# Stage boundaries of a macaron kernel: semaphores from zero, one barrier, constants loaded in the first router, and the mixer's last result in halves

## The edit

Only the router's semaphores still get a start value; in the other stages they start at zero, nothing is added to them, and the barrier of `start` is left out. `load_consts` runs no block of its own: the router issues the two first constants behind its first load of `x`, POOL writes the epsilons there, and PE and ACT wait for what they need. In `top_tokens` the wide iota is written by ACT behind the search and no longer by POOL at the start. The mixer's last sequence has its statistics, norm, transposes, copies and logits in two halves of four tiles, and DVE reads the logits of the sequence before it between the halves of the norm.

```diff
     def start(self):
         for n, sem in enumerate(self.from_start):
             engines[n % len(engines)].sem_inc(sem, START)
-        self.nc.all_engine_barrier()
+        if self.from_start:
+            self.nc.all_engine_barrier()
...
 (router)
             def _(sp):
...
                         sp.dma_start(xs[:, k], xv[:, at:at + G, :]).then_inc(x_loaded[k], 16)
+                        if i == 0 and k == 0:
+                            for view, array in late.first:
+                                sp.dma_start(view, array).then_inc(first_loaded, 16)
...
             def _(pool):
+                for n, value in enumerate((LN_EPS, RMS_EPS, LN_EPS * RMS_EPS)):
+                    pool.memset(late.eps[:, n:n + 1], value).then_inc(eps_ready, 1)
...
             def _(act):
+                act.wait_ge(eps_ready, 3)
...
             def _(pe):
+                pe.wait_ge(first_loaded, 16 * len(late.first))
...
 (top_tokens; likewise experts' neighbours and the mixer: N.sem(n) becomes N.sem(n, 0), START + n becomes n)
-            @block.gpsimd
-            def _(pool):
-                pool.tensor_copy(iota_wide, bc(c["iota128"], 2, [P, P, HOT_T])).then_inc(iota_ready, 1)
-                pool.wait_ge(iota_ready, START + 1)
...
                     act.activation(signs[:, 2 * HALF:3 * HALF], src[:, HALF:2 * HALF], ACT.Sign, bias=bound[:, 3:4], scale=-1.0,
                                    accum_out=cnt_s[:, 1:2]).then_inc(signs_counted, 1)
-                act.wait_ge(prob_stored, START + 16)
+                act.copy(iota_wide, bc(c["iota128"], 2, [P, P, HOT_T])).then_inc(iota_ready, 1)
+                act.wait_ge(iota_ready, 1)
+                act.wait_ge(prob_stored, 16)
...
 (mixer)
+        def dve_last(dve, ch):
+
+            b = BATCH - 1
+            on(dve, "out_ready", b + 1)
+            for its in tiles_of:
+                for t in range(its.start, its.stop):
+                    last = dve.bn_stats(stats[:, t, :], xin[b % 2][:, t, :])
+                ch.link(dve, last)
+                for t in range(its.start, its.stop):
+                    last = dve.bn_aggr(mv_o[:, t, :], stats[:, t, :])
+                last.then_inc(S["var_o_ready"], 1)
+            on(dve, "onT_done", b)
+            dve.wait_ge(on_stored, b * 16)
+            for n, its in enumerate(tiles_of):
+                on(dve, "sd_o_ready", b + n + 1)
+                ch.link(dve, dve.reciprocal(sd_o[:, its], sd_o[:, its]))
+                for t in range(its.start, its.stop):
+                    last = dve.tensor_scalar(on_rows[:, t, :], xin[b % 2][:, t, :], mv_o[:, t, 0:1], sd_o[:, t:t + 1], ALU.subtract, ALU.mult)
+                last.then_inc(S["on_ready"], 1)
+                if n == 0:
+                    dve_logits(dve, b - 1)
+            dve_logits(dve, b)
...
             dve_out(dve, back)
-            dve_logits(dve, back - 1)
+            if back + 1 < BATCH:
+                dve_logits(dve, back - 1)
...
                 act.preload_act_table_set("sqrt_and_others")
-                act_sd_o(act, BATCH - 1)
-                act_onT(act, BATCH - 1)
+                for n, its in enumerate(tiles_of):
+                    on(act, "var_o_ready", BATCH + n)
+                    if n == 0:
+                        on(act, "on_ready", BATCH - 1)
+                    act.activation(sd_o[:, its], mv_o[:, its, 1], ACT.Sqrt, bias=c["ln_eps"]).then_inc(S["sd_o_ready"], 1)
+                for n, sl in enumerate(halves):
+                    on(act, "onT_done", BATCH + n)
+                    on(act, "lg_done", BATCH - 1)
+                    act.copy(onT[:, sl], psC[:, sl]).then_inc(S["onT_ready"], 1)
...
-                pe_onT(pe, BATCH - 1)
-                pe_logits(pe, BATCH - 1)
+                on(pe, "gu_ready", 6 * BATCH)
+                on(pe, "onT_ready", BATCH - 1)
+                for n, its in enumerate(tiles_of):
+                    on(pe, "on_ready", BATCH + n)
+                    for t in range(its.start, its.stop):
+                        last = pe.transpose(psC[:, tile(t)], on_rows[:, t, :], c["ident"])
+                    last.then_inc(S["onT_done"], 1)
+                on(pe, "lg_read", BATCH - 1)
+                for n, its in enumerate(tiles_of):
+                    on(pe, "onT_ready", BATCH + n)
+                    for t in range(its.start, its.stop):
+                        last = pe.matmul(psD[:, t * EXPERTS:(t + 1) * EXPERTS], onT[:, tile(t)], c["Ws"], start=True, stop=True)
+                last.then_inc(S["lg_done"], 1)
...
 (load_consts)
-    N.start()
-    with nc.Block() as block:
-        @block.sync
-        def _(sp):
-            for n in first:
-                sp.dma_start(views[n][:], arrays[n]).then_inc(loaded, 16)
-            sp.wait_ge(loaded, START + 16 * len(first))
...
```

More of the change, by code:

```diff
@@ L41, with __init__ @@
 class Chain:
-    def __init__(self, sem, per_turn=0):
-        self.sem, self.per_turn, self.turn, self.n = sem, per_turn, 0, 0
+    def __init__(self, sem, per_turn=0, first=START):
+        self.sem, self.per_turn, self.turn, self.n, self.first = sem, per_turn, 0, 0, first
     def start(self, turn):
@@ L55, in wait @@
     def wait(self, eng, n=None):
-        eng.wait_ge(self.sem, START + self.turn * self.per_turn + (self.n if n is None else n))
+        eng.wait_ge(self.sem, self.first + self.turn * self.per_turn + (self.n if n is None else n))
     def link(self, eng, ins):
@@ L128, in bc, with router @@
     return ap.unsqueeze(axis).to_broadcast(shape)
-def router(nc, tag, x, normed, logits, c, late=None):
+def router(nc, tag, x, normed, logits, c, late):
     G, GROUPS = 8, 4
@@ L152, in router @@
         var_ready, sd_ready, dve_chain, turns_passed = (N.sem(n) for n in ("var_ready", "sd_ready", "dve_chain", "turns_passed"))
-        consts_loaded, consts_cast = N.sem("consts_loaded", 0), N.sem("consts_cast", 0)
+        consts_loaded, consts_cast, first_loaded, eps_ready = (
+            N.sem(n, 0) for n in ("consts_loaded", "consts_cast", "first_loaded", "eps_ready"))
         N.start()
@@ L165, in _ @@
                         sp.dma_start(xs[:, k], xv[:, at:at + G, :]).then_inc(x_loaded[k], 16)
-                    if i == 0 and late:
+                        if i == 0 and k == 0:
+                            for view, array in late.first:
+                                sp.dma_start(view, array).then_inc(first_loaded, 16)
+                    if i == 0:
                         for view, array in late.loads:
                             sp.dma_start(view, array).then_inc(consts_loaded, 16)
-                if late:
-                    sp.wait_ge(consts_loaded, 16 * len(late.loads))
+                sp.wait_ge(consts_loaded, 16 * len(late.loads))
             @block.gpsimd
             def _(pool):
[L174 to L178, removed]
+                for n, value in enumerate((LN_EPS, RMS_EPS, LN_EPS * RMS_EPS)):
+                    pool.memset(late.eps[:, n:n + 1], value).then_inc(eps_ready, 1)
+                pool.wait_ge(consts_loaded, 16 * len(late.loads))
+                for small, view in late.casts:
+                    pool.tensor_copy(small, view).then_inc(consts_cast, 1)
+                pool.wait_ge(consts_cast, len(late.casts))
             def moments(dve, chain, i, k):
@@ L298, in top_tokens @@
             eq_ranked, gt_counted, eq_counted, sel_ranked, sel_counted, slot_ready, slot_T, prob_stored = (
-                N.sem(n) for n in ("chain", "lg_ready", "exp_ready", "prob_ready", "rows_ready", "q_ready", "cnt_ready",
+                N.sem(n, 0) for n in ("chain", "lg_ready", "exp_ready", "prob_ready", "rows_ready", "q_ready", "cnt_ready",
                                    "tot_ready", "gt_ready", "eq_ranked", "gt_counted", "eq_counted",
@@ L302, in top_tokens @@
         out_filled, iota_ready, bound_ready, signs_counted, value_ready, cnt_zeroed, split_done = (
-            N.sem(n) for n in ("out_filled", "iota_ready", "bound_ready", "signs_counted", "value_ready", "cnt_zeroed", "split_done"))
+            N.sem(n, 0) for n in ("out_filled", "iota_ready", "bound_ready", "signs_counted", "value_ready", "cnt_zeroed", "split_done"))
         T3 = [P, TILES, EXPERTS]
@@ L309, in _ @@
             def _(dve):
-                chain = Chain(chain_sem)
+                chain = Chain(chain_sem, first=0)
                 dve.memset(cnt_v[:], 0.0).then_inc(cnt_zeroed, 1)
                 dve.memset(cnt_s[:], 0.0).then_inc(cnt_zeroed, 1)
-                dve.wait_ge(cnt_zeroed, START + 2)
+                dve.wait_ge(cnt_zeroed, 2)
                 chain.link(dve, dve.tensor_tensor(lg[:], logits.rearrange("p (t e) -> p t e", e=EXPERTS),
@@ L317, in _ @@
                 dve.tensor_tensor(lg[:], lg[:], bc(top[:], 2, T3), ALU.subtract).then_inc(lg_ready, 1)
-                dve.wait_ge(exp_ready, START + 1)
+                dve.wait_ge(exp_ready, 1)
                 chain.link(dve, dve.tensor_reduce(den[:], prob[:], AXX, ALU.add))
@@ L321, in _ @@
```

(96 more changed lines are left out.)

12 lines of the change are left out of this document (3 added, 9 removed).

## What the kernel has to compute

```python
x = x + 0.5 * ffn(layernorm(x))     # expert-choice mixture of 8 experts
x = x + mixer(layernorm(x))         # a state-space scan with a gated feed-forward
x = x + 0.5 * ffn(layernorm(x))     # the same mixture again

def ffn(x, Ws, bs, W1, b1, W2, b2):          # x flattened to 8192 tokens
    prob = softmax(x @ Ws + bs).T            # 8 x 8192
    vals, routes = top_k(prob, 1024)         # each expert takes its best 1024 tokens
    xin = x[routes]
    h = gelu(einsum('ekd,edf->ekf', xin, W1) + b1)
    out = (einsum('ekf,efd->ekd', h, W2) + b2) * vals
    return zeros.at[routes].add(out)
```

## Where the time went without the edit

| what | us |
|---|---|
| median of 3 runs (lowest, highest) | 1297.78 (1296.90, 1298.51) |
| the profiled execution, its own time | 1297.05 |
| its span in the profile | 1294.9 |
| PE, DVE, ACT, POOL busy | 938.2, 705.1, 511.9, 427.5 |
| last scatter issue of the first experts begins (1.56 us long) | 360.00 |
| first instructions of the mixer | 372.61 |
| last sequence of the mixer: statistics of its 8 tiles, their aggregation (DVE) | 1.63, 0.64 |
| its deviation (ACT), reciprocal and norm of its 8 tiles (DVE) | 0.30, 0.20, 2.14 |
| its 8 transposes (PE), their copy from PSUM (ACT) | 1.97, 1.01 |

### Its profile

One profiled execution on the slowest core, in us unless ns is written; L12 is line 12 of the kernel. 1 busy time (PEld: TensorE's weight loads), 2 busy tenths in 40 slices (PEclk: granted clock), 3 DMA queues, 4 the chain that ended last, 5 costly groups with the idle time before them and its releaser, 6 DMA issues. The chain is left out here.

```text
span 1294.9 us, 24781 instructions
## 1 busy us (share of the span) xinstructions
PE 938.2 (72%) x10256; PEld 704.4 (54%) x10256; DVE 705.1 (54%) x1555; ACT 511.9 (40%) x741; POOL 427.5 (33%) x295
## 2 busy tenths in 40 slices
PE   4833797778705289788988998888783439797864
PEld 3833565555503266666675757565653436575643
DVE  6466623331147877967896779655344673432210
ACT  1232132222228486657665756443422412222221
POOL 0000578888721201020102010200000006788885
PEclk9999998889857599999998899989885557988987
DMA  7360233333350111040212111212002012433342
GB/s 202 104 138 1 63 57 65 71 57 63 36 122 1 33 30 29 13 98 19 49 37 66 35 36 35 66 35 50 19 12 47 1 37 41 74 59 63 56 63 26
DMA packets 106445, 68.21 MB, mean 53 GB/s; under 512 B 26145, under 2 KB 101025, under 8 KB 106273
## 3 DMA queue, kind: packets, MB, share of 16 engines
q1 hardware_dynamic: 59072, 44.63, 13.1%
q0 software_dynamic: 22528, 17.32, 10.5%
q10 hardware_dynamic: 24736, 4.72, 2.0%
HBM read 36.62 MB, written 25.69 MB: 48 GB/s over the span
## 5 line engine op out<-in xcount | busy, mean ns | idle before, releaser
L544 POOL DMA_INDIRECT f_e_rows<-normed,f_e_idx x128 | 142.9, 1116 | 183.4 <-DVE f_e_idx L508 145.0
L586 ACT ACTIVATE f_e_hid<-f_e_psH,f_e_we 128x512 f32<-128x512 f32 x128 | 88.0, 687 | 226.9 <-PE f_e_psH L618 224.6
L516 DVE TENSOR_TENSOR f_e_res<-f_e_psO,f_e_we 128x512 f32<-128x512 f32 x32 | 22.1, 692 | 262.4 <-PE f_e_psO L628 262.4
L628 PE MATMUL f_e_psO<-f_e_we,f_e_hid 128*128 128x128 f32 x1024 | 137.8, 300 | 5.4 <-ACT f_e_hid L586 5.3
L618 PE MATMUL f_e_psH<-f_e_rowsT,f_e_we 128*128 128x512 f32 x256 | 138.9, 676 | 1.4 <-ACT f_e_rowsT L579 1.3
L628 PEld LDWEIGHTS f_e_psO<-f_e_we,f_e_hid 128*128 128x128 f32 x1024 | 134.4, 215 | 9.9 <-ACT f_e_hid L586 9.9
L557 POOL DMA_INDIRECT out<-f_e_res,f_e_idx x64 | 104.7, 1635 | 27.8 <-issue 19.0
L557 POOL DMA_INDIRECT x<-f_e_res,f_e_idx x64 | 103.9, 1623 | 27.4 <-issue 18.3
L618 PEld LDWEIGHTS f_e_psH<-f_e_rowsT,f_e_we 128*128 128x128 f32 x256 | 49.2, 212 | 67.9 <-ACT f_e_hid L586 42.5
L597 PE MATMUL f_e_psL<-f_e_ids,f_e_hot 128*128 128x16 bf16 x1024 | 66.7, 207 | 20.2 <-DVE f_e_hot L501 20.2
L1817 POOL TENSOR_TENSOR m_xin<-m_xin,m_h 128x1024 f32<-128x1024 f32 x8 | 19.4, 2425 | 181.5 <-DVE m_inc L1040 181.5
(11 more groups left out here) (316 smaller groups left out, 1908.8 us busy)
## 6 DMA issues: line engine op xcount, KB each, us to landing
f_e_we<-in_expert_w SPq DMA_DIRECT2D x16, 578.0 KB, 3.9
f_r_xs<-in_x SPq DMA_DIRECT2D x8, 512.0 KB, 6.3
normed<-f_r_xn ACTq DMA_DIRECT2D x8, 512.0 KB, 4.4
m_a<-x SPq DMA_DIRECT2D x8, 512.0 KB, 4.8
m_xin<-x SPq DMA_DIRECT2D x8, 512.0 KB, 5.2
m_Y<-m_YP SPq DMA_DIRECT2D x16, 256.0 KB, 3.7
m_X<-m_XP SPq DMA_DIRECT2D x64, 64.0 KB, 2.5
out<-m_xin SPq DMA_DIRECT2D x8, 512.0 KB, 3.2
```

Of the source, the lines that this page charges most:

```text
L516: dve.tensor_tensor(res[k][:], psO[u % 2][:].rearrange("p (c d) -> p c d", d=P), bc(we[e % 2][:, B2_AT:EXPERT_ROW], 1, [P, UCOLS, P]), ALU ...
L544: pool.indirect_dma_start(rows[k][:, n, :], None, normed[:, :], bass.IndirectOffsetOnAxis(idx[:, e, at:at + 1], 0)).then_inc(gathered[k], 16)
L586: act.activation(hid[k][:, f, :], psH[f % 2][:], ACT.Gelu_apprx_tanh, bias=we[e % 2][:, B1_AT + f:B1_AT + f + 1]).then_inc(hid_ready, 1)
L628: last = pe.matmul(psO[u % 2][:, n * P:(n + 1) * P], hid[u % 2][:, f, n * P:(n + 1) * P], we[e % 2][:, W2_AT + f * P:W2_AT + (f + 1) * P], ...
```

## Measured

Faster: a run takes 1.2% less time than it did.

The changed kernel takes 1281.9 us (median of 4 runs, 1279.19 to 1289.12) against 1298.14 us of the kernel before (median of 4 runs, 1296.90 to 1306.69): a ratio of 0.9875, 95% interval 0.9844 to 0.9905. The profiled execution of it took 1281.86 us and spans 1280.1 us, 14.8 us less than before; PE's granted clock is 0.869 (0.871 before).

A forecast was written before the change was run, and what follows sets the result against it. Bound taken: one engine's work with all others waiting, nothing overlapping a boundary. Start 3.4 + mixer's end 4.8 + boundaries 5 + iota 3.1 = 16.3 us, taken as 15.8, giving 1282 us, between 1276 and 1288.

The forecast's parts named there:

- Boundaries: At the stage boundaries: five lose a barrier, each search five increments per engine, the mixer about twenty; 5 us together.
- The iota: Search's first addition, 2.25 us while POOL writes the iota, falls to 0.69 us with the copy on ACT; 3.1 us.
- twice: The first addition's fall from 2.25 to 0.69 us was counted for both searches, 3.1 us together.
- The mixer's end: Last statistics to last logits' copy: the 2.64 us wait goes and halves overlap, 14.8 us becomes 10; worth 4.8 us.
- The start: Router issues x first, at about 1.4 us instead of 4.84, constants landing while DVE works; worth 3.4 us.
- Some of it may be taken back by DMA landings that now end a stage: Across the stages: deduction from the summed gains of 16.3 us, so that 15.8 us was taken.
- the forecast's premise that each microsecond removed at a boundary reaches the end: At boundaries where all other engines wait for one: nothing overlaps, so each microsecond removed there should reach the end.
- The way to a slower time that was named: Shifted stages move PE's clock drops into the mixer's matmuls, costing 20 us, about 1302 us; chance of slower 0.03.

## Afterwards

### Why the prediction was right, and where its terms were not

The forecast was 1282 us, between 1276 and 1288, as the sum of four gains less a little that is taken back; the kernel takes 1281.9 us. The main cause is waiting at places that all the work behind them had to pass, the stage boundaries, the start and the mixer's end, so that most of what was removed reached the end: 16.4 us were gained in these stretches, the mixer's first load gave back 0.9 us of it and the two searches 0.7 us, and the profiled span is 14.8 us shorter. The 16.4 us are made up of 6.5 us at the five stage boundaries, 5.1 us at the mixer's end, 3.1 us at the start, and 1.7 us from the iota.

- **Boundaries, forecast 5 us, measured 6.5 us: right in mechanism, the mixer's share too small.** A barrier was priced at 0.4 us and each increment of an engine at 0.1 us, estimates that fit the difference between a boundary with five increments for each engine and one with none. By these prices the entry into the experts gains 0.4 us each time, into a search 0.9 us and into the mixer 2.4 us; it gained 0.33 and 0.37 us, 0.95 and 1.22 us, and 3.62 us. The price was too low for PE's increments: with spare increments and the barrier put back, 21 of PE's stretched over 3.0 us, 0.15 us each, and 21 of POOL's over 1.5 us; PE came to the barrier at 368.8 us, the other four between 366.9 and 367.5 us; and the wait from the last scatter issue to the mixer was 10.98 us against 7.43 us with neither. With the increments but no barrier it was 9.05 us. So about 1.6 us of the 3.6 us were each engine's own increments, and 2 us the barrier behind them, in which four engines waited for PE, whose first matmul of the mixer came 12 us later anyway.
- **The iota, forecast 3.1 us, 1.55 in each search: the step that failed is "twice".** It was read from the second search alone and assumed of the first. The first search's addition has its logits in PSUM and took 0.69 us with POOL's copy beside it, before the change and with the iota put back on POOL. In these profiles only an operation with both inputs in SBUF waits for the copy to end: 2.25 us for the second search's addition, 0.81 us for the first search's subtraction, which meets only the copy's last 0.3 us. The gain was 1.56 + 0.13 = 1.7 us. The Trainium skill, "SBUF — State Buffer", section "Who interferes with whom", says that a DVE instruction with two SBUF inputs contends with a GpSimd instruction that reads SBUF, and one with at most one SBUF input, outside the 2-port performance modes, does not. The traces agree: beside the copy the addition took 2.25 us with two, 0.69 us with one.
- **The mixer's end, forecast 4.8 us: 5.1 us.** The estimate was that 10 us would be left of 14.8; it was 9.71 us. It had two parts, and one run tells them apart: with the logits of the sequence before read first again the stretch is 12.32 us, so 2.6 us come from not waiting for them and 2.5 us from the halves. The store of the last normed rows did not take it back: it is issued at 970.08 us, lands 3.4 us later, and the last logits' copy ends at 974.69 us.
- **The start, forecast 3.4 us: 3.1 us,** and 3.3 to 3.4 us in the four later profiles; at the router's last logit the five are 2.7 to 3.3 us ahead. The first load is issued at 1.81 us, not at the forecast 1.4 us, behind the router's own increments and its barrier, which stay. That the constants land in time behind the load is read from the traces; this part of the change was not tried by itself.
- **"Some of it may be taken back by DMA landings that now end a stage", forecast 0.5 us: it was 0.9 us, at the beginning of a stage, and 0.7 us more in the searches, where the longer wait is DVE's for PE's count.** The mixer's first statistics follow their load's issue by 4.92 to 5.41 us in the three profiles without increments ahead of it, and by 4.20 to 4.31 us in the three with them, the kernel before among these. Why the issue is slower there is open: the increments both delay the load by 1.6 us and stand ahead of it in SP's queue, and no run parts the two. In each search one round is 0.3 to 0.4 us longer in the same three profiles without increments, always the same one; with the increments alone it is not, in either search, and with increments and barrier only in the first, by 0.26 us. The cause is open too. So of the 6.5 us at the boundaries 4.8 us stay, and the forecast's premise that each microsecond removed at a boundary reaches the end holds for three quarters of it.
- These misses, 1.5 us too little for the boundaries, 1.4 us too much for the iota and 1.1 us too little for what is given back, cancelled in part. By the stretches 14.8 us are left of the forecast 15.8 us, and the profiled spans differ by as much; the medians differ by 16.2 us. That the total lies 0.1 us from the forecast is luck, as the runs of the changed kernel alone spread over 10 us.
- The way to a slower time that was named, PE's clock drops moving into the mixer, did not come: the mixer's body had a granted clock of 0.90 before and 0.91 after and was 1.36 us shorter. But the body varies by more than any of these terms missed: in the six profiles it took 595.6 to 602.7 us, and the profile after the change has the shortest. The stretches after the change and with the iota on POOL (window, its length, then busy time and count of PE, weight load, DVE, ACT and POOL, granted clock, DMA share, GB/s):

```profile
369.39:964.98 595.59, 482.31 (x7384) 348.18 (x7384) 425.94 (x793) 340.60 (x419) 68.72 (x29) 0.91 0.17 41
```

```profile
367.48:970.13 602.65, 489.60 (x7384) 353.86 (x7384) 427.43 (x793) 340.64 (x419) 67.73 (x29) 0.89 0.17 40
```

The same 7384 matmuls are 7.3 us longer at the lower granted clock, while DVE, ACT and POOL differ by 1.5 us at most, and the stretch is 7.1 us longer. The clock need not be all of it: with the increments alone the body is 5.5 us longer than after the change and its matmuls only 2.8 us. Measured later, beside a median of 1299.28 us for the kernel before, the kernels with the increments alone, with the iota on POOL and with the earlier logits read first lie 3.5 to 4.4 us above the changed kernel, where the stretches explain 1.7 to 2.6 us, less what the stages behind return. Differences of that size are told by the stretch, not by the whole.

### What to carry to other kernels

A boundary at which all engines wait is worth most of its length, but look at what the stage behind gives back: here 6.5 us were cut from five boundaries and 4.8 us stayed. Its price is that of the slowest queue in it: count what each engine's queue has to pass between two barriers and price each engine by its own trace, as the same 21 increments took 3.0 us on PE and 1.4 to 1.9 us on the others; and let state begin at the value that clearing leaves. Where one engine's operation is longer than its twin of the same shape, look at which memories its inputs lie in and at what POOL does beside it, for each place of use separately. When a small change is judged on a kernel whose untouched parts vary by more than it brings, compare the stretches between two fixed events.

### What the runs showed of the hardware that was not expected

- A bare semaphore increment is listed with 17 to 51 ns, but with the spare increments put back 21 in a row took 1.4 us on ACT, 1.5 on POOL, 1.7 on SP, 1.9 on DVE and 3.0 on PE, from the first start to the last.
- Four issues of the same four loads took 3.81 to 3.88 us in the kernel before and in the two with increments put back, with and without a barrier, and 4.53 to 5.03 us in the three profiles in which SP comes to them straight from the barrier that ends the stage before. The first of them landed 4.1 to 4.2 us after its issue in the one case and 4.8 to 5.3 us in the other.
- A DVE operation of 0.69 us that stood behind POOL's copy ended 0.54 to 0.55 us after it, in both searches, whether it had met the copy for 0.27 or for 1.70 us.
- Without increments ahead of a search one of its 15 rounds was 0.3 to 0.4 us longer, the same one in three profiles (in the first search 3.21 to 3.22 us, with increments alone 2.82 us; in the second 3.16 to 3.17 us against 2.81 us); the cause is open.
